# Turning the edge features three blocks ahead before a block's aggregation, in the second layer of a graph network

### What is the reference?

```python
def _L0_gnn_ref(x, edge_index, edge_attr, We, be, W1, b1, W2, b2, gamma, beta):
    msg = jax.nn.relu(x[src] + edge_attr @ We + be)
    aggr = jax.ops.segment_sum(msg, dst, num_segments=x.shape[0])
    h = x + aggr
    h = jax.nn.relu(h @ W1 + b1) @ W2 + b2
    ...  # batch normalization over the nodes
    return jax.nn.relu(h)

def _L1_gnn_ref(x, edge_index, edge_attr, W1, b1, W2, b2, Ws, bs, Wn, bn):
    h = jax.nn.relu(edge_attr @ W1.T + b1)
    w = h @ W2.T + b2
    msg = w * x[src]
    agg = jax.ops.segment_sum(msg, dst, num_segments=x.shape[0])
    return jax.nn.relu(x @ Ws.T + bs + agg @ Wn.T + bn)

x = _layernorm(x + _L0_gnn_ref(x, edge_index, edge_attr_32, ...), axis=-1)
x = _layernorm(x + _L1_gnn_ref(x, edge_index, edge_attr_17, ...), axis=-1)
```

### What does the change do?

In the second layer `turn_edges` of block b+3 (the last stage) is placed ahead of `aggregate` of block b in TensorE's program. The first layer keeps its order.

```diff
@@ -847,8 +847,12 @@
                         s = t * RING + (u + layer * BLOCKS)
                         for n in range(1, ahead + 1):
                             stage_of(t, u, n)
-                        aggregate(u, s, *rounds.reach(u), messages_ready)
-                        stage_of(t, u, ahead + 1)
+                        if layer:
+                            stage_of(t, u, ahead + 1)
+                            aggregate(u, s, *rounds.reach(u), messages_ready)
+                        else:
+                            aggregate(u, s, *rounds.reach(u), messages_ready)
+                            stage_of(t, u, ahead + 1)
                         if layer == 0 and isinstance(t, int):
                             for n in range(2 * (t * RING + u), min(2 * (t * RING + u + 1), XT_GROUPS)):
                                 turn_x(n)
```

### Where does the old version spend its time?

One profiled execution on the slowest core, in us unless ns is written; L12 is line 12 of the kernel. 1 busy time (PEld: TensorE's weight loads), 2 busy tenths in 40 slices (PEclk: granted clock), 3 DMA queues, 4 the chain that ended last, 5 costly groups with the idle time before them and its releaser, 6 DMA issues.

```text
span 3876.4 us, 95581 instructions
## 1 busy us (share of the span) xinstructions
PE 2626.9 (68%) x15238; PEld 2187.7 (56%) x15239; DVE 1652.1 (43%) x8195; ACT 783.0 (20%) x2130; POOL 2868.7 (74%) x3085
## 2 busy tenths in 40 slices
PE   4655555555555565565478778887878787878787
PEld 3433343343333343343377777777777777777776
DVE  3355565555556565565522332323233322232233
ACT  2212121211212122121611211111111111111111
POOL 7777777777777777777477777777777777777775
PEclk8877777777778777777557776777677777777777
DMA  4322222222222222222322222222222222222221
GB/s 107 72 55 56 56 55 55 56 56 56 55 55 56 55 56 57 55 55 52 112 47 51 52 54 54 52 50 54 52 50 52 54 54 52 52 54 54 51 53 44
DMA packets 207889, 219.84 MB, mean 57 GB/s; under 512 B 96554, under 2 KB 159328, under 8 KB 207624
## 3 DMA queue, kind: packets, MB, share of 16 engines
q0 software_dynamic: 95808, 147.35, 18.1%
q1 hardware_dynamic: 100840, 68.05, 6.3%
q10 hardware_dynamic: 10976, 2.13, 0.3%
HBM read 207.61 MB, written 9.60 MB: 56 GB/s over the span
## 4 chain that ended last, share of the span: by engine, by line
PE 29%; issue 20%; POOL 12%; ACTq 12%; DVE 9%; DVEq 8%; SPq 3%; ACT 3%; DMA 2%; POOLq 0%
POOL g L640 12%; PE bank L738 10%; ACTq L403 9%; PE bank L749 9%; PE bank L760 8%; DVEq L416 5%; DVE xgT L419 5%; ACTq L401 2%; SPq L403 2%; DMA g<-in_x_dram,idx 2%; ACT hT L1026 1%; DVE g L1241 1%; PE bank L719 1%; DVEq L361 1%; PE bank L806 1%
## 5 line engine op out<-in xcount | busy, mean ns | idle before, releaser
L640 POOL DMA_INDIRECT g<-x_rows,idx x1519 | 1437.1, 946 | 486.7 <-issue 477.2
L640 POOL DMA_INDIRECT g<-in_x_dram,idx x1475 | 1397.1, 947 | 456.8 <-issue 441.6
L760 PEld LDWEIGHTS bank<-onehot,g 128*96 128x96 f32 x6272 | 835.6, 222 | 117.1 <-issue 110.5
L760 PE MATMUL bank<-onehot,g 128*96 128x96 f32 x6272 | 828.1, 304 | 4.5 <-issue 4.5
L749 PE MATMUL bank<-V_s,hT 97*128 97x96 f32 x3136 | 496.9, 324 | 361.8 <-ACT hT L1026 194.9
L419 DVE COPY xgT<-spare 96x4 uint8 x4928 | 546.6, 198 | 444.5 <-issue 444.1
L749 PEld LDWEIGHTS bank<-V_s,hT 97*128 97x128 f32 x3136 | 464.4, 234 | 431.3 <-issue 259.0
L728 PE MATMUL bank<-be_rows,pick 128*128 128x384 bf16 x392 | 172.9, 441 | 687.1 <-DVE g L1241 514.9
L738 PE MATMUL bank<-eaT,V_pad 68*96 68x128 f32 x3136 | 541.1, 346 | 4.5 <-ACT eaT L922 4.5
L922 ACT COPY eaT<-bank 128x256 f32<-128x256 f32 (+1 forms) x392 | 146.0, 372 | 1954.8 <-PE bank L719 1175.9
L738 PEld LDWEIGHTS bank<-eaT,V_pad 68*96 68x96 f32 x3136 | 505.8, 221 | 4.9 <-ACT eaT L922 4.9
(11 more groups left out here) (111 smaller groups left out, 1103.9 us busy)
## 6 DMA issues: line engine op xcount, KB each, us to landing
gx<-in_x_dram SPq DMA_DIRECT2D x3528, 0.4 KB
gx<-x_rows SPq DMA_DIRECT2D x3528, 0.4 KB
gx<-in_x_dram ACTq DMA_DIRECT2D x2744, 0.4 KB
gx<-x_rows ACTq DMA_DIRECT2D x2744, 0.4 KB
ea<-in_edge_attr_dram SPq DMA_DIRECT2D x196, 128.0 KB
g<-x_rows,idx POOLq DMA_INDIRECT x1519
g<-in_x_dram,idx POOLq DMA_INDIRECT x1475
ea<-in_edge_attr_dram SPq DMA_DIRECT2D x196, 68.0 KB
```

What stands on the lines that cost most here:

```text
L640: nc.gpsimd.indirect_dma_start(out=g[:, u, j * D:(j + 1) * D], out_offset=None, in_=table[:, :], in_offset=bass.IndirectOffsetOnAxis(ap=id ...
L760: last = nc.tensor.matmul(ps_agg[0:D, 0:WINDOW], g[:, u, j * D:(j + 1) * D], of[:, j, :], start=(j == 0), stop=(j == TILES - 1))
```

### How long did it take before?

| | |
|---|---|
| median of three runs | 3896.26 us |
| the profiled execution, its own time | 3878.29 us |
| its span in the profile | 3876.4 us |
| mean granted TensorE clock | 0.748 |
| TensorE matmuls busy | 2626.9 us (68%) |
| TensorE weight loads busy | 2187.7 us (56%) |
| VectorE busy | 1652.1 us (43%) |
| ScalarE busy | 783.0 us (20%) |
| GpSimd busy | 2868.7 us (74%) |

### What did the forecast say?

The prediction took GpSimd's gathers to set the second layer's pace. From 3896 us it subtracted 9 us, 8 us of GpSimd's waits and 1 us at the tail, for 3887 us, with a range of 3873 to 3900 us.

### What happened to the run time?

The edit saved 1.2% of the run time.

With the change the kernel takes 3850.99 us (median of four runs, 3850.84 to 3851.15) against 3896.28 us (median of four, 3887.43 to 3918.84) for the kernel before in the same comparison. The ratio is 0.9875 with a 95% interval of 0.9833 to 0.9917: 45 us less, or 1.25%.

A forecast was written before the change was run, and what follows sets the result against it.

The forecast's parts named there:

- GpSimd's gathers bound the second layer: Second layer: GpSimd's 1519 gathers set the pace, 946 ns each, with about 463 of 486.7 us idle time belonging to issue.
- Most of TensorE's waits for ScalarE's relu vanish: Second layer: most of TensorE's 183 us standing still for ScalarE's copy and relu would vanish, as ScalarE runs during the aggregation.
- TensorE has slack against the gathers: Second layer: the vanished 183 us hardly reach the end; TensorE's new headroom turns into waits for gathered rows.
- 23 us is the ceiling: Before the last gather: GpSimd's real waits, for a free slot or indices, cap the gain at some 23 us.
- 8 us of it arrive: GpSimd's waits: earlier aggregation frees slots earlier, less 0.38 us for the transpose put ahead; 8 us taken as gain.
- 1 us at the tail: Tail: ScalarE fetches its last single rows a little earlier, for a gain of 1 us.
- The way to slower: Transpose waits for SyncE's edge load, delaying aggregation: GpSimd waits 0.5 us in 49 rounds, 25 us, 3920 us; slower overall 0.08.

### Why was the prediction off by 36 us?

**The cause of the 45 us.** In the second layer of the kernel before, GpSimd's gathers did not set the pace alone. TensorE transposed the features of block b+3 only after it had aggregated block b; ScalarE, which has to copy them before its relus and its single-row DMAs, stood idle meanwhile, and TensorE and VectorE then waited for ScalarE. This loop took 39.1 us a round in the one profile that shows it free of the gathers, a little more in slower runs, against 38.8 us for the gathers. When 49 gathers (61 us of GpSimd's work) were left out of the kernel before, its time moved by only 13 us, from 3904.11 us in that comparison to 3890.74 us, and GpSimd waited 79 us in the profile: the loop alone, with the gathers out of its way, still took 40 us more than the changed kernel. With the change the loop is shorter than the gathers: the same 49 gathers left out brought 58 us (3792.83 against 3850.99 us). Holding ScalarE until the aggregation in the changed kernel took the whole gain back, to 3900.97 us where the kernel before had 3899.02 us, and letting ScalarE do its relus ahead of the copy in the kernel before brought nearly the whole gain without moving the transpose, 3854.83 us.

**GpSimd's gathers bound the second layer, at 946 ns and about 0.305 us of issue each.** Right as a floor: with the change each takes 944 ns, with 0.307 us before it, and hardly any waits are left. Wrong as a reading of the kernel before, where a second loop was as slow.

**Most of TensorE's waits for ScalarE's relu vanish.** Right: from 2100 to 3780 us they fell from 173.0 to 53.0 us. In their place TensorE waits for VectorE, which waits for gathered rows: its waits for VectorE's product before the same matmuls rose from 133.5 to 257.4 us.

**TensorE has slack against the gathers, so its waits hardly reach the end.** This is the step that failed. The slack was judged by how rarely GpSimd waited. But beside a loop of nearly the same pace an engine also waits rarely and shortly. The sum of 20 us of waits looked like accidents and was the mark of two paces within 1% of each other. With 49 gathers less to do, GpSimd did not finish 61 us sooner but 13 us, so TensorE and the engines around it had no slack. That those waits are not each decisive does hold: without the square root in the kernel before, TensorE waited 223.6 us for the relu and the time was still 3855.82 us. Each of the three shortenings that were tried (the early transpose, the relus ahead of the copy, no square root) was enough to bring the loop under the gathers, or nearly.

**23 us is the ceiling of what can be won before the last gather, and 8 us of it arrive.** Both terms were too small. Of the 23 us of waits in the profiled execution not 8 but 20.1 us went away, and the gathers themselves took 3.8 us less (946 to 944 ns each), which the sum had at nothing: 23.9 us between the first and the last gather. And the ceiling was read from an execution of 3878.29 us, 18 us faster than the median of 3896.28 us that it was subtracted from. No profile of a median execution is there to show those 18 us as waits, and what makes one run slower than another is open: longer runs also tended to have a lower granted clock (3930.28 us at 0.728, 3872.89 us at 0.743). That they are waits of GpSimd is inferred from the changed kernel with ScalarE held, whose profiled execution of 3927.43 us had 63.7 us more idle time before its gathers and a stretch of gathers longer by the same 63.7 us. With the ceiling raised by 18 us the sum would have been 23 + 18 + 1 = 42 us, for 3854 us.

**1 us at the tail.** Right in size: 22.8 us from the last gather's start to the end became 21.9 us. That ScalarE's earlier single rows are the reason was not tested.

**The way to slower: the transpose waits for its edge load and holds up the aggregation.** It did not happen: after the first gather of the second layer no idle time before a gather reached 0.4 us in the changed kernel's profile; in that of the kernel before thirteen did.

Left open: how the loop's length divides among its terms (the relu, the square root, the wait for the single rows, the matmuls at low clock after a hold), and how much of the 45 us the clock carries. Delaying the square root in the changed kernel raised VectorE's wait from 44.5 to 97.8 us and cost nothing (3849.93 us), so the loop then had room, but how much room it has was not measured beyond one gather a round.

### What carries over to other kernels?

An engine that is busy without a break but for rare short waits need not be the only bound: leave out some of its work and see whether the time follows. Compare the profiled execution's own time with the median before using its waits as a ceiling; where runs of one kernel differ by 1% and more, the missing waits may be in the runs that were not profiled. In a software pipeline over several engines, issue first the short operation that another engine's long chain waits for, and behind it the longer one that only frees a slot.

### What did the runs show of the hardware?

The gathers kept an even beat. One indirect DMA of 128 rows of 384 bytes held GpSimd for 944 to 947 ns (medians of the second layer), in kernels of very different waits alike, with 0.30 us between two of them when nothing was waited for. The kernels that it bounds with room to spare repeated within 0.3 to 3.1 us (3850.84 to 3851.15, 3849.53 to 3850.3, 3791.28 to 3794.42). The two that are bound by it only just, with the relus first and without the square root, spread over 9 and 10 us, and kernels held back by the loop of waits over 24 to 52 us.

The gather's span is not the transfer. In the tail of the kernel with the change, VectorE waits for rows after GpSimd's last gather has ended:

```profile
3827.05 0.94 POOL L640 DMA_INDIRECT g<-x_rows,idx  x1 [0.30 <-issue]
3829.67 0.56 DVE L1245 TENSOR_TENSOR g<-bank,g 128x384 f32<-128x384 f32 x1 [3.91 <-DMA g<-x_rows,idx]
```

The gather ends at 3827.99 us, and VectorE starts 1.68 us later. The page "Perfetto Trace Analysis" of the Trainium skill, section "DMA Instruction — SWDGE (GPSIMD)", says that the profiler ends such an instruction when the descriptors have been generated and not when the data have moved; these rows agree.
